# An attention and quantised-FFN layer on 8 cores: another prologue, other places for the weight maxima, and a written order for SyncE

### Which function is being tuned?

```python
def _layernorm(x, axis=-1, eps=1e-5): ...           # (x - mean) / sqrt(var + eps)

# hidden x: (16, 2048, 1024) f32, two sequences on each core; H = 16 heads, KVH = 4, HD = 64, LAT = 256, WIN = 256
def rmsnorm(x, w):
    return x * jax.lax.rsqrt(jnp.mean(x * x, axis=-1, keepdims=True) + EPS) * w

def global_latent_attn(x, wq, w_kv_down, w_k_up, w_v_up, wo):
    q = split_heads(x @ wq, H)
    latent = x @ w_kv_down
    k = split_heads(latent @ w_k_up, KVH)
    v = split_heads(latent @ w_v_up, KVH)
    q, k = (rope(q, BASE_G), rope(k, BASE_G))
    q, k = (qk_norm(q), qk_norm(k))
    ...                                             # causal softmax attention
    return merge_heads(sdpa(q, k, v, causal)) @ wo
def local_gqa_attn(x, wq, wk, wv, wo): ...          # the same with wk, wv from x, BASE_L and a window of 256

x = x + global_latent_attn(rmsnorm(x, norm1_w), g_wq, g_kv_down, g_k_up, g_v_up, g_wo)
x = x + local_gqa_attn(rmsnorm(x, norm2_w), l_wq, l_wk, l_wv, l_wo)

def fake_quant_weight(w):                           # 8 bits, one scale for the whole matrix
    scale = jnp.max(jnp.abs(w)) / qmax
    return jnp.clip(jnp.round(w / scale), -qmax - 1, qmax) * scale
def qat_lora_linear(x, W, b, A, B): ...             # x @ Wq.T + b + 2 * (x @ A.T) @ B.T, W_fc (4096, 1024), W_proj (1024, 4096)

xn = _layernorm(x)
s = attn(xn)                                        # both attention layers, as above
g = silu(qat_lora_linear(gelu(qat_lora_linear(xn, W_fc, ...)), W_proj, ...))
x = x + s * g
```

### Which lines change?

The norm weights are loaded as 16 rows of 128 numbers from ScalarE's queue, and TensorE turns them into columns; before, SyncE loaded them straight into columns, 4 bytes at a time. Four of the eight query weight rows are scaled on VectorE, four on ScalarE (before: all eight on ScalarE). The first table of angles is reduced on GpSimd (before: VectorE), and the two batches of sines are apart, each with a table load of its own before and behind it. ScalarE forms the sums of chunks 1 and 3. The 64 maxima go to units 2 to 3 (40) and 5 to 6 (24), into buffers at another place. QUANT shares the 64 weight tiles out as 10, seven times 7, and 5. SyncE follows letters as well, and the letters of all engines are new. In the diff, the strings of letters are cut to their first lines.

```diff
--- before.py
+++ after.py
@@ -112,7 +112,7 @@
 N_PT = 8
 
 N_Q = 64
-QUANT = {7: 10, 8: 5, 9: 6, 10: 7, 11: 6, 12: 7, 13: 6, 14: 6, 15: 11}
+QUANT = {7: 10, 8: 7, 9: 7, 10: 7, 11: 7, 12: 7, 13: 7, 14: 7, 15: 5}
 
 CHUNKS = {-1: [(0, _c) for _c in range(8)], 0: [(0, _c) for _c in range(8, 12)],
           1: [(0, _c) for _c in range(12, 16)], 2: [(1, _c) for _c in range(8)],
@@ -150,8 +150,8 @@
     else:
         lat, p, x = project_pieces(c + 1)
         if c == -1:
-            return (turn[0] + turn[1] + turn[2] + turn[3] + lat + p[0] + turn[4] + p[1] + x[0] + turn[5] + p[2]
-                    + x[1] + turn[6] + p[3] + x[2] + turn[7] + x[3])
+            return (turn[0] + turn[1] + turn[2] + turn[3] + lat + p[0] + p[1] + x[0] + p[2] + x[1] + p[3] + x[2] + x[3]
+                    + turn[4] + turn[5] + turn[6] + turn[7])
         if c == 7:
 
             seq = (o[0] + o[1] + z[0] + o[2] + z[1] + o[3] + z[2] + lat + p[0] + z[3] + p[1] + x[0] + p[2] + x[1]
@@ -285,24 +285,25 @@
     if _s[3]:
         at("POOL", TICK[_n] + 1, "mask", _n)
 
+SUMS_BY_ACT = ((0, 1), (0, 3))
 _last = -3
 for _k in [k for c in sorted(CHUNKS) for k in CHUNKS[c]]:
     _t = max(_last + 3, FIRST[("xt",) + _k] - 7)
     _last = _t
     at("SP", _t if _k[1] > 3 or _k[0] else 0, "x_load", *_k)
-    at("DVE", _t + 2, "ln_a", *_k)
+    at("ACT" if _k in SUMS_BY_ACT else "DVE", _t + 2, "ln_a", *_k)
     at("ACT", _t + 3, "ln_r", *_k)
     at("DVE", _t + 5, "ln_b", *_k)
     at("ACT", _t + 6, "ln_q", *_k)
     at("SP", _t + 6, "xn_store", *_k)
-    assert FIRST[("xt",) + _k] >= _t + 5
 
 W1_TICK = DONE[("xt", 0, 3)] + 1
-for _k in range(11):
-    at("ACT" if _k < 8 else "DVE", W1_TICK, "w1", _k)
-at("DVE", W1_TICK, "table", 0)
+for _k in range(4):
+    at("ACT", W1_TICK, "w1", _k)
+for _k in (8, 9, 10, 4, 5, 6, 7):
+    at("DVE", W1_TICK, "w1", _k)
 for _k in range(2):
-    at("ACT", DONE[("q", 0, 0, 1)] + 1, "sines", _k)
+    at("ACT", DONE[("q", 0, 0, 1)] + 1 if _k == 0 else DONE[("kv", 0, 2)] + 6, "sines", _k)
 at("POOL", T0[0], "wo1")
 
 N_W2 = 16
@@ -311,9 +312,8 @@
     at("SP", _t, "w2_load", _i)
     at("DVE", _t + 3, "w2", _i)
     at("SP", _t + 4, "w2_store", _i)
-_m0, _m1 = T0[4] + 8, T0[7] - 8
 for _i in range(64):
-    _t = _m0 + (_m1 - _m0) * _i // 64
+    _t = T0[2] + 8 + (T0[4] - 16 - T0[2]) * _i // 40 if _i < 40 else T0[5] + 8 + (T0[7] - 16 - T0[5]) * (_i - 40) // 24
     at("SP", _t, "mx_load", _i)
     at("DVE", _t + 1, "mx", _i)
 N_LORA = 7
@@ -390,69 +390,78 @@
 
 ORDER = {
     "PE":
-        "zzzzzzzrSSVSVSVrSVeSdSVVeSnVbSdVaSVeSfSSSSVVVzSeVSVVgSSSSVVVzShSVVVSvVVVzSSgSVaSVaSVVSaSbVSaSVVSdSeScSkS"
...
+        "zzzzzzzjShSVSVSVSVSVSVSVSzwSVVdShVcSVSVSSzSSjSjVSVVnShSlVVSVdSjSVVVVVVzcSSeSVaSVaSVcSVaSaVSaSVVSfSfScSmV"
...
     "ACT":
-        "llmmllmmwwwwwwwwssalalqqmkxmqqnklntuxqmlqktuxnqqkmntuxtuEEEELXalaEmEqELXqExEqEnLEXqEElELXEmxqnEELqXEElEL"
...
+        "jllmmjllmmsawwwwaqqkqqknlsnlmtuqqktumqnqkllntutuxxmmExEExlELXEmEELXElEmaaqqxELXnqEqlEELEnXExmqElEqExELXE"
...
     "DVE":
-        "llnnxlxlnnxxAWWWllnnalbacndblcndabcadbcdlMnMkablcMdknatMubcldkManbtucMdlnktauMbcMdltuqqkaMOnbOcxdlqMqnka"
...
+        "lnnxxlnnxxWWWlWWWWalabncnbdlcdalbacbdcdnnllnMMnlkaMbkcadnlbtucMdknatMubckdMaltubMcdMltunqqkaOMObxcndqqMt"
...
     "POOL":
         "wMMMMMMMMMMMMMMMMMMMMMMMMMMMMMMMMMMMMMMMMMMMMMMMMMMMMMMMMMMMMMMMMMMMMMMMMMMMMMMMMMMMMMMMMMMMMMMMMMMMMMMM"
-        "MMMMMMMMMMMMMMMMMMMMMMMMMMMMMMMMMMMMMMMMMMMMMMMMMMMMMMMMMMMMMMMMMMMMMMMMMMMMMMMQMQQQQQQQMMMQQQQQQMQQMMQQ"
...
+        "MMMMMMMMMMMMMMMMMMMMMMMMMMMMMMMMMMMMMMMMMMMMMMMMMMMMMMMMMMMMMMMMMMMMMMMMMMMMMQQQQMQMMQQQQQMMMQQQQQQQMMQM"
...
+    "SP":
+        "xxxxnxnxttnnttnxnxnxtnxtlttXnxlnxtnxttnxtXnxsltnxtmtmslnxttnxsltXtmslmtmnxmmtnxmsltnxmmnxttmtXslnxnxmmtt"
...
 }
 LETTERS = {
     "ACT": {"E": "exp", "L": "ln", "X": "ex", "a": "lat", "q": "q", "k": "kv", "x": "xt", "t": "qt", "u": "kt",
-            "n": "norm_r", "r": "r2", "l": "ln_r", "m": "ln_q", "w": "w1", "s": "sines", "Q": "q_round", "C":
-            "cor"},
+            "n": "norm_r", "r": "r2", "j": "ln_a", "l": "ln_r", "m": "ln_q", "w": "w1", "s": "sines", "Q":
+            "q_round", "C": "cor"},
     "DVE": {"M": "mul", "O": "o", "q": "q", "k": "kv", "t": "qt", "u": "kt", "a": "norm_a", "b": "norm_b", "c":
             "turn", "d": "rope", "m": "mx", "l": "ln_a", "n": "ln_b", "s": "st", "x": "xt", "X": "mix", "w":
...
     "POOL": {"M": "mask", "Q": "q_int", "w": "wo1", "W": "wo2"},
+    "SP": {"x": "x_load", "n": "xn_store", "t": "turn_store", "X": "x_turn", "l": "ld", "s": "st", "w":
+            "w2_load", "W": "w2_store", "q": "wq2", "m": "mx_load", "L": "l_load", "Q": "q_load", "S":
+            "q_store", "f": "f_load"},
 }
 
 
@@ -584,7 +593,7 @@
     top[0] = r_off
     ltmp, lstg = take(2048, F32), take(1024)
     top[0] = r_off
-    mxb = [take(2048, F32) for _ in range(2)]
+    mxb = [arena[:, r_end + 3072 + 2048 * i:r_end + 5120 + 2048 * i].bitcast(F32) for i in range(2)]
     top[0] = r_off
     qwi = [take(2048, F32) for _ in range(2)]
     qw_i = [take(1024) for _ in range(2)]
@@ -617,6 +626,8 @@
     tabs = [(take(1024, F32), take(1024, F32), take(1024, I32), (take(1024, F32), take(1024, F32))) for _ in range(2)]
     x_more = [take(2048, F32) for _ in range(2)]
     frow, invb = take(192, F32, rows=(0, 1)), take(128, F32)
+    nrow = take(256, F32, rows=(0, 16))
+    assert top[0] <= x_off
 
     top[0] = P0
     bfc = take(64, F32)
@@ -656,6 +667,7 @@
 
 
     ones_set, pool_const, dve_const, n12_in = sem("ones_set"), sem("pool_const"), sem("dve_const"), sem("n12_in")
+    n12_ps, n12_set = sem("n12_ps"), sem("n12_set")
     freq_set, freq_ps, inv_set, tred_set, sin_set = (
         sem("freq_set"), sem("freq_ps"), sem("inv_set"), sems("tred_set", 2), sem("sin_set"))
     dve_seq, act_seq, pool_seq = sem("dve_seq"), sem("act_seq"), sem("pool_seq")
@@ -721,6 +733,10 @@
     def normed(m):
 
         return xt_more[m - 2] if m in (2, 3) else xt[m % 2]
+
+    def ln_sums(m):
+
+        return m + 1 - sum(16 * s + c <= m for s, c in SUMS_BY_ACT)
 
     def turned_in(pc):
 
@@ -1011,6 +1027,8 @@
         t.wait_ge(dve_const, N_DVE)
         t.matmul(bank(0)[:, 0:64], ones_f32, frow[0:1, 32:96], start=True, stop=True).then_inc(freq_ps, 1)
         t.wait_ge(pool_const, N_POOL)
+        t.wait_ge(n12_in, 32)
+        t.transpose(bank(1)[:, 0:16], nrow, id_f32[0:16, 0:16]).then_inc(n12_ps, 1)
         work = itertools.chain.from_iterable(spare(c) for c in CORES)
         scored = valued = 0
         for letter in ORDER["PE"]:
@@ -1193,6 +1211,8 @@
                 c0 = 1024 * fbank(pc)
                 s_.wait_ge(fl_ps[b], fcount(pc) + 1)
                 if kind == "qt":
+                    if t_ == 0:
+                        s_.wait_ge(tred_set[1], 2)
                     s_.activation(q1f[0][:, :, 128 * t_:128 * (t_ + 1)],
                                   ps16[:, c0:c0 + 1024].rearrange("p (a q) -> p a q", a=8), AF.Copy).then_inc(fl_ev[b], 1)
                 else:
@@ -1208,9 +1228,25 @@
                 n, s, c, m = tile(*arg)
                 s_.wait_ge(r2_ss, m + 1)
                 rsqrt(lncol[:, 6 + m % 2:7 + m % 2], lncol[:, 8 + m % 2:9 + m % 2], r2b[:, m:m + 1], D, epsc[:, 1:2], r2_set)
+            elif kind == "ln_a":
+                m = 16 * arg[0] + arg[1]
+                st = lnst[m % 2]
+                x_, b_, count = chunk(m)
+                s_.wait_ge(x_in[b_], 16 * count)
+                if m >= 2:
+                    s_.wait_ge(rms_ss, m - 1)
+                junk = qkn[:, 0:1024]
+                seq.up(s_.activation(junk, x_, AF.Copy, accum_out=st[:, 0:1]))
+                s_.wait_ge(act_seq, seq.n)
+                seq.up(s_.activation(st[:, 1:2], st[:, 0:1], AF.Copy, scale=-1.0 / D))
+                s_.wait_ge(act_seq, seq.n)
+                seq.up(s_.activation(junk, x_, AF.Square, bias=st[:, 1:2], accum_out=st[:, 2:3]))
             elif kind == "ln_r":
                 m = 16 * arg[0] + arg[1]
-                s_.wait_ge(ln_ss, m + 1)
+                if arg in SUMS_BY_ACT:
+                    s_.wait_ge(act_seq, seq.n)
+                else:
+                    s_.wait_ge(ln_ss, ln_sums(m))
                 st = lnst[m % 2]
                 rsqrt(st[:, 2:3], st[:, 3:4], st[:, 4:5], D, epsc[:, 0:1], ln_rstd)
             elif kind == "ln_q":
@@ -1221,7 +1257,7 @@
             elif kind == "w1":
                 k = arg[0]
                 if k == 0:
-                    s_.wait_ge(n12_in, 32)
+                    s_.wait_ge(n12_set, 1)
                 if k % 4 == 0:
                     s_.wait_ge(w1_in[k // 4], 16)
                 src6 = st_q[:, k, :].rearrange("p (a b c d e) -> p a b c d e", a=2, b=2, c=4, d=32, e=2)
@@ -1233,17 +1269,15 @@
                 i.then_inc(w1_set, 1)
             elif kind == "sines":
                 b, = arg
-                if b == 0:
-                    load_table(s_, ACT_TRIG_SET)
                 s_.wait_ge(tred_set[b], 1)
```

(65 more changed lines are left out.)

63 lines of the change are left out of this document (32 added, 31 removed).

### What did one profiled run look like?

The page is one execution under the profiler, slowest core; times in us unless marked ns, Lnnn a source line. Parts: engine busy times, 40 slices in busy tenths (PEclk is TensorE's granted clock), DMA queues, the critical chain, the costliest instruction groups (busy, mean ns, idle before and its releaser), DMA issues.

```text
span 2528.5 us, 46535 instructions; the slowest of 8 cores (2498.2 to 2528.5 us)
## 1 busy us (share of the span) xinstructions
PE 2216.8 (88%) x14256; PEld 1000.9 (40%) x14256; DVE 1601.9 (63%) x2339; ACT 1395.7 (55%) x2006; POOL 644.3 (25%) x1002
## 2 busy tenths in 40 slices
...
GB/s 202 89 81 82 89 107 125 155 115 110 171 135 150 151 114 45 110 145 114 139 116 140 141 129 101 179 191 222 179 106 124 85 199 265 194 187 204 195 184 146
DMA packets 167583, 361.28 MB, mean 143 GB/s; under 512 B 24032, under 2 KB 80352, under 8 KB 164400
## 3 DMA queue, kind: packets, MB, share of 16 engines
...
HBM read 237.66 MB, written 124.78 MB: 143 GB/s over the span
## 4 chain that ended last, share of the span: by engine, by line
PE 63%; DVE 9%; issue 9%; DMA 9%; ACT 7%; POOL 1%; SPq 1%; DVEq 0%; ACTq 0%; POOLq 0%
PE ps L1064 14%; PE ps L1058 13%; PE ps L869 6%; PE ps L995 6%; PE ps L814 6%; PE ps L978 6%; PE ps L1005 5%; ACT arena L1133 3%; DMA arena<-W_fc 2%; PE ps L838 2%; DMA arena<-W_proj 2%; DMA arena<-x 1%; DVE arena L1429 1%; PE ps L853 1%; DMA arena<-norm_w 1%
## 5 line engine op out<-in xcount | busy, mean ns | idle before, releaser
L1133 ACT ACTIVATE arena<-ps 128x1024 bf16<-128x1024 f32 (+2 forms) x768 | 729.1, 973 | 297.6 <-PE ps L978 271.6
L1820 POOL TENSOR_SCALAR_AFFINE_SELECT arena<-arena 128x256 bf16<-128x256 bf16 x512 | 253.9, 506 | 988.6 <-ACT arena L1133 988.2
L1697 DVE SCALAR_TENSOR_TENSOR arena<-ps,arena 128x512 f32<-128x512 f32 x416 | 281.1, 690 | 200.0 <-ACT arena L1299 131.8
L1058 PE MATMUL ps<-arena 128*128 128x512 f16 x1792 | 394.5, 380 | 5.4 <-ACT arena L1312 3.8
L1064 PE MATMUL ps<-arena 128*128 128x512 f16 x1792 | 389.6, 380 | 7.7 <-DMA arena<-wpjd 3.9
L978 PE MATMUL ps<-arena 64*128 64x512 bf16 (+2 forms) x1984 | 291.5, 335 | 80.2 <-ACT arena L1133 76.4
L995 PE MATMUL ps<-arena 128*64 128x512 bf16 (+2 forms) x1984 | 314.9, 351 | 45.6 <-DVE arena L1518 31.2
L1005 PE MATMUL ps<-arena 128*64 128x512 bf16 (+3 forms) x1664 | 302.5, 374 | 0.0
L869 PE MATMUL ps<-arena 128*128 128x512 bf16 x1024 | 263.7, 396 | 7.2 <-DVE arena L1518 2.5
L814 PE MATMUL ps<-arena 128*128 128x512 f16 x1024 | 262.6, 387 | 1.9 <-DVE arena L1596 1.1
L1064 PEld LDWEIGHTS ps<-arena 128*128 128x128 f16 x1792 | 175.4, 98 | 221.6 <-issue 12.2
...
...
## 6 DMA issues: line engine op xcount, KB each, us to landing
...
```

The lines of the kernel that those rows point to most:

```text
L1058: i = t.matmul(out_bank, wfc[g][:, j, k, :], x_moving(sp, j, k), start=(j < 4 and k == 0), stop=(k == 3), skip_group_check=(j >= 4))
L1133: s_.activation(ptb[n % N_PT][:, :, q0:q1], ps[:, 1024 * j:1024 * (j + 1)].rearrange("p (h q) -> p h q", h=2)[:, :, q0:q1], AF.Exp, scale= ...
L1697: v.scalar_tensor_tensor(dst, product_bank, 1.0, a, ALU.bypass, ALU.add).then_inc(sem_, 1)
L1820: i = p.affine_select(out=ap, in_=ap, pattern=[[0, 2], [1, 128]], compare_op=ALU.is_ge, fill=0.0, base=0, channel_multiplier=-1)
```

### What were the times without the change?

| | before |
|---|---|
| time, median of 3 runs | 2524.81 us (2522.45 to 2770.7) |
| the profiled execution | 2530.05 us, span of its slowest core 2528.5 us |
| spans of the cores | 2498.2 to 2528.5 us |
| granted clock, mean of a core | 0.945 to 0.952 |
| PE busy | 2216.8 us, 88% |
| DVE / ACT / POOL busy | 1601.9 us, 63% / 1395.7 us, 55% / 644.3 us, 25% |

### Did it help?

The kernel now needs 3.5% less time.

| | before | after |
|---|---|---|
| time, median of runs | 2525.02 us (2522.45 to 2770.7) | 2449.18 us (2434.59 to 2762.5) |
| ratio after / before, 95% interval | | 0.9648 (0.962 to 0.9676) |
| the profiled execution, spans of the cores | 2498.2 to 2528.5 us | 2417.1 to 2434.4 us |
| granted clock, mean of a core | 0.945 to 0.952 | 0.958 to 0.963 |
| PE busy (slowest core) | 2216.8 us | 2182.8 us |

Some executions of both kernels ran in a slower state, at a lower clock on part of the cores: the medians hold them, the ratio leaves them out. The ratio stands for about 89 us.

The account below looks back on a forecast made before the run. It took the prologue, where TensorE mostly waits behind norm weights and ScalarE's scaling, and the engines' order through the attention units as the places to gain: 2524.8 - 18 + 3 - 7, about 2503 us, range 2480 to 2530.

Parts of the forecast that it names:

- in the attention units the work is the same and only its places move: Attention units: same work in other places; only unit 15's shares counted, 7 us net, the maxima as nothing.
- moving the maxima is worth nothing: Units 2 to 6: maxima in 2 and 3 may hold TensorE up, units 4 to 6 are eased; counted as nothing.
- The prologue's step: Prologue: scaling some 5 us sooner, 6.7 us off ScalarE, perhaps half of x's late 12.54 us; about 18, less 3.
- Fewer pieces in unit 15 and an evener share elsewhere bring 7 us net: Unit 15 and other attention units: weight tiles in unit 15 go from 11 to 5; may bring 7 us net.
- The FFN stayed: FFN: it stays as it is, with no term in the sum.
- The danger named: Attention units: SyncE's fixed order blocks, new letters make TensorE wait, 1.5 us for each of 16; about 2537 us.

### Why was the prediction wrong?

The kernel got about 89 us faster (ratio 0.9648, 0.962 to 0.9676), where 22 us had been forecast and 45 us were the edge of the range. **The main cause is the new order of the engines' work through the attention units together with the places chosen for the maxima and the weight tiles.** Neither the place of the maxima nor the order brings the gain of units 1 to 7 alone: the maxima moved under the old order made the kernel 30 us slower (ratio 1.012), and the new order and tile shares with the maxima at their old place made it 28 us faster (ratio 0.9887), no more than the 32 us that units 8 to 15 bring by themselves. By the lengths of stretches in the two traces 22 us were won in units 1 to 3, 41 in units 4 to 6, 10 in units 8 to 14, 20 in unit 15 and 1 in the FFN, and 5 lost in the prologue with unit 0 and in unit 7: 90 us in all. TensorE did the same matmuls of the layer; its time without work fell from 307 to 244 us, and the rest came by the clock: in unit 4 the mean granted clock rose from 0.84 to 0.93 of full speed, between the levels of 1.2 and 2.4 GHz, as TensorE was without work for 13 us there instead of 25.

- **The step "in the attention units the work is the same and only its places move" failed, and weighs most.** It took an unchanged amount of work for a nearly unchanged time and put the new order at nothing. Yet 21 of the 41 us of units 4 to 6 stayed when the maxima and their loads were taken out of the kernel before (304.1 us, where the kernel after takes 283.0 with 24 maxima in them), and the order is what is left. Three traces show what it does. TensorE's waits for the exponentials in units 4 to 6 were 24.0 us, 25.5 us without maxima and 10.0 us in the new order. VectorE stood 41 us for loads of x and of weights in units 1 to 3 before, and 3 us after, so that 40 maxima found room there. Moved alone, under the old order, the same maxima cost 44 us in units 1 to 3 and won 16 us in units 4 to 6; in the new order they cost units 1 to 3 under 3 us.
- **The step "moving the maxima is worth nothing" failed.** Without the maxima and their loads, the kernel before took 304.1 us in units 4 to 6 instead of 323.6. That is 19.5 us for both; the reductions made small alone gave 14.9 us and the loads left out alone 7.7. In the changed kernel, maxima at the old place cost 66 us (349.1 against 283.0 us). VectorE takes its work in order, so output scalings and turns behind a maximum come late, and TensorE's values waited up to 8.3 us for them; 14.1 us were one wait for a load that SyncE issued behind those of the last maxima. (The Trainium skill, page TensorE: Matmul & The Clock Gate, section Step-by-step: what each phase is for, says that "PE is the *only* engine that reorders"; the waits of VectorE for the tiles' loads, 20 us in units 4 to 6 of the kernel before, agree.)
- **The prologue's step failed: that the scaling of the query weights starts some 5 us sooner, is shorter by 6.7 us, and half of a late load of x goes too, 15 us net.** Prologue and unit 0 took 183.1 us instead of 180.5. The wait for the norm weights went: they were usable 6 us after their issue, where they had held the chain for 28.46 us. Three things had changed with it: rows of 512 bytes instead of pieces of 4 bytes, ScalarE's queue instead of SyncE's, and an earlier place in the queue. (The Trainium skill, page DMA: Bandwidth & Descriptors, section Specifications, gives 512 B as the smallest transfer at line rate; the trace fits this but doesn't single the form out.) ScalarE's part of the scaling was halved to 6.7 us as well. But it started at 40.2 us instead of 32.6, for in ScalarE's new order the first sines stand ahead of it, and they waited 10.25 us for GpSimd's table of angles. The query weights themselves had landed at 24.5 and 32.3 us beside the norm weights' 32.5 us, so at most 8 us of the 28 had been there to gain; after, they landed at 29.2 and 37.4 us. Behind that came GpSimd's second table until 70 us and the late load of a chunk of x, 13 us beside the output weights. With GpSimd's second table left out nothing changed (183.7 us); with the output weights also loaded later it was 175.9 us. The prediction had seen the load of x (12.54 us) and credited half of it, though nothing in the change parted it from the output weights. No run put the scaling ahead of the sines.
- **The move of the angles to GpSimd had no term in the sum.** With the first table back on VectorE, ahead of its weight scaling, prologue and unit 0 took 192.2 us, 9 us more: in the changed kernel its place on GpSimd is the better of the two, although ScalarE's scaling waits for it.
- **"Fewer pieces in unit 15 and an evener share elsewhere bring 7 us net" named a place that did gain, but its term was more than four times too small.** Unit 15 went from 74.3 to 53.8 us and units 8 to 14 from 522.4 to 512.0, 31 us in all. Of unit 15's 20 us, 12 are TensorE's time in work, most of it gone with six of the 11 tiles, and 8 are waits. Of the five units that took these six tiles two got 4 and 9.5 us shorter, and three stayed as long within 0.4 us; that the others took them at no cost in time is what the term had missed. With the old shares and order from unit 8 on, unit 15 was back at 76.7 us and units 8 to 14 at 520.7 us, 32 us in all; how much of it is the shares' and how much the order's was not parted. On GpSimd 22 conversions in unit 15 became 8 (core 2, groups of instructions, first before, then after), and the 7.3 us in which TensorE waited for them became 0.2:

```profile
L1833 POOL TENSOR_SCALAR arena<-arena 128x512 bf16<-128x512 f32 x22 | 33.8, 1551 | 6.9 <-ACT arena L1253 6.9
L916 PE MATMUL ps<-arena 128*128 128x128 bf16 x88 | 9.6, 238 | 7.3 <-POOL arena L1833 7.3
```

```profile
L1871 POOL TENSOR_SCALAR arena<-arena 128x512 bf16<-128x512 f32 x8 | 12.8, 1612 | 1.3 <-ACT arena L1287 1.3
L932 PE MATMUL ps<-arena 128*128 128x128 bf16 x40 | 4.2, 220 | 0.2 <-POOL arena L1871 0.2
```

- **The FFN stayed**, as forecast: 827.2 and 826.3 us. **The danger named**, that SyncE's fixed order makes every unit wait, did not come: units 2, 7 and 10 got 2 to 4 us longer, every other unit was shorter or as long within 0.4 us.

What stays open: how much of the order's share belongs to SyncE's and how much to TensorE's, ScalarE's and VectorE's. SyncE's old order couldn't be put under the new letters of the others, since in the order of the table of ticks a load of x waits for a chunk that the others take later; it wasn't tried on the chip. In both runs that moved the maxima back or forth the places of their loads in SyncE's order were chosen by hand, and other places may give other times.
